# Reordering the junction of two attentions and the last batch of a fused cross-attention kernel

**Profile.** One profiled execution on the slowest core, in us unless ns is written; L12 is line 12 of the kernel. 1 busy time (PEld: TensorE's weight loads), 2 busy tenths in 40 slices (PEclk: granted clock), 3 DMA queues, 4 the chain that ended last, 5 costly groups with the idle time before them and its releaser, 6 DMA issues.

```text
span 631.3 us, 11446 instructions
## 1 busy us (share of the span) xinstructions
PE 565.3 (90%) x4361; PEld 365.7 (58%) x4361; DVE 471.6 (75%) x923; ACT 335.6 (53%) x655; POOL 368.7 (58%) x280
## 2 busy tenths in 40 slices
PE   8769999989999999797788989989899998989884
PEld 7435555555656554465445656667576665756563
DVE  4876889898988899986787868757676785865343
ACT  2516556556555554664157665665666465644420
POOL 5035575656666667733567768584775749575320
PEclk9969999999999999999999999989899898999997
DMA  3643404040403130122264544435354344234000
GB/s 116 137 122 102 130 28 110 15 123 4 121 17 108 31 93 2 50 69 80 49 162 97 149 98 102 113 80 135 76 133 98 77 120 97 62 86 99 1 0 16
DMA packets 20376, 52.19 MB, mean 83 GB/s; under 512 B 6167, under 2 KB 10072, under 8 KB 20258
## 3 DMA queue, kind: packets, MB, share of 16 engines
q1 hardware_dynamic: 19888, 51.33, 31.5%
q10 hardware_dynamic: 434, 0.13, 0.1%
HBM read 16.42 MB, written 0.23 MB: 26 GB/s over the span
## 4 chain that ended last, share of the span: by engine, by line
PE 64%; DVE 13%; issue 8%; POOL 7%; ACT 3%; DMA 2%; SPq 2%; POOLq 0%; DVEq 0%; ACTq 0%
PE banks L1418 10%; PE banks L1211 7%; PE banks L1171 7%; PE banks L1133 7%; PE banks L1404 6%; PE banks L1381 5%; POOL arena L982 4%; PE banks L1155 4%; PE banks L1114 4%; DVE arena L618 4%; PE banks L1117 3%; DVE arena L461 3%; PE banks L1428 2%; PE banks L1111 2%; PE banks L1202 2%
## 5 line engine op out<-in xcount | busy, mean ns | idle before, releaser
L618 DVE SCALAR_TENSOR_TENSOR arena<-banks,arena 128x500 f32<-128x500 f32 x192 | 129.9, 732 | 43.1 <-POOL arena L982 21.8
L461 DVE TENSOR_REDUCE arena<-banks 112x1 f32<-112x500 f32 x192 | 124.0, 674 | 30.2 <-PE banks L1133 29.4
L982 POOL TENSOR_TENSOR arena<-arena 128x1500 f32<-128x1500 f32 x32 | 99.3, 3104 | 43.4 <-DMA arena<-arena 42.0
L936 POOL TENSOR_TENSOR arena<-arena 125x896 f32<-125x896 f32 x48 | 100.5, 2093 | 33.5 <-ACT arena L1602 32.1
L1686 ACT ACTIVATE arena<-banks 125x448 f32<-125x448 f32 (+1 forms) x112 | 58.0, 518 | 104.1 <-PE banks L1404 102.3
L1602 ACT ACTIVATE arena<-banks 125x896 f32<-125x896 f32 x96 | 87.6, 914 | 13.2 <-PE banks L1155 12.3
L1418 PE MATMUL banks<-arena 125*128 125x224 f32 x360 | 91.4, 366 | 0.0
L627 DVE TENSOR_REDUCE arena<-banks 120x2 f32<-120x1500 f32 (+1 forms) x32 | 56.9, 1778 | 32.7 <-PE banks L1381 22.2
L1211 PE MATMUL banks<-arena,wk_hi 128*128 128x500 f16 x192 | 58.8, 389 | 16.3 <-DVE arena L618 15.6
L1133 PE MATMUL banks<-arena 96*112 96x500 f16 x192 | 71.3, 401 | 1.7 <-DVE arena L461 0.8
L1404 PEld LDWEIGHTS banks<-ident,arena 120*125 120x125 f32 (+1 forms) x416 | 59.4, 188 | 21.3 <-issue 10.4
(11 more groups left out here) (193 smaller groups left out, 843.2 us busy)
## 6 DMA issues: line engine op xcount, KB each, us to landing
arena<-arena SPq DMA_DIRECT2D x128, 187.5 KB, 3.4
arena<-arena SPq DMA_DIRECT2D x96, 93.8 KB, 2.2
ctx_nat<-in_ctx SPq DMA_DIRECT2D x8, 672.0 KB
ctx_nat<-in_ctx SPq DMA_DIRECT2D x5, 750.0 KB
arena<-in_ctx SPq DMA_DIRECT2D x2, 750.0 KB
ctx_nat<-in_ctx SPq DMA_DIRECT2D x3, 250.0 KB
arena<-arena SPq DMA_DIRECT2D x2, 375.0 KB, 9.5
arena<-in_cos SPq DMA_DIRECT2D x1, 750.0 KB, 4.2
```

Source lines behind the costliest of these rows:

```text
L461: dve.tensor_reduce(max3[0:112, k // 3, k % 3:k % 3 + 1], bank[0:112, 0:NB], AX.X, ALU.max)\
L618: ins = dve.scalar_tensor_tensor(out=to, in0=bank, scalar=kb[:, a:a + 1], in1=table_j[:, cols_j], op0=ALU.add, op1=ALU.mult)
L936: pool.tensor_tensor(psum[0:KP], pt[0][0:KP] if k == 1 else psum[0:KP], pt[c % RING_P][0:KP], ALU.add).then_inc(pooled, 1)
L982: pool.tensor_tensor(kr[b.s][:, a, 0:S], kr[b.s][:, a, 0:S], us[a % 2], ALU.add)\
```

**Old kernel.**

- median of 3 runs: 636.99 us (635.81 to 637.71)
- profiled execution: 633.11 us, span 631.3 us
- TensorE busy: 565.3 us (90%)
- VectorE busy: 471.6 us (75%)
- GpSimd / ScalarE busy: 368.7 / 335.6 us (58% / 53%)
- chain that ended last: TensorE 64%, VectorE 13%, issue 8%, GpSimd 7%
- TensorE in 302 to 313 us: busy 7.54 of 11.00 us
- TensorE in 313 to 332 us: busy 16.72 of 19.00 us, granted clock 0.91
- TensorE in 577 to 600 us: busy 20.14 of 23.00 us
- TensorE in 600 to 621 us: busy 17.24 of 21.00 us
- TensorE in 621 to 631.3 us: busy 3.07 of 10.30 us, granted clock 0.67

**Task.**

```python
x = x + tanh(g_xattn[0]) * attn0(layernorm(x), ctx, ctx)          # 16 heads of depth 8, softmax, biases
x = x + tanh(g_ffn[0])   * ffn0(layernorm(x))                     # weights rounded to -1, 0, 1; relu; 128 -> 512 -> 128
# attn1: keys and values from the 1500 context rows and the 56 latents, 8 heads of depth 64
ln = layer_norm(layernorm(x), gamma_l, beta_l); xn = layer_norm(ctx, gamma_x, beta_x)
q = ln @ Wq * 64 ** -0.5;  k = concat(rope(xn @ Wk), ln @ Wk);  v = concat(xn @ Wv, ln @ Wv)
x = x + tanh(g_xattn[1]) * (softmax(q k^T) v) @ Wo
# ffn1: tokens and weight rounded to 8-bit steps, product, scales, bias
x = x + tanh(g_ffn[1]) * linear8(layernorm(x))
```

**Patch.** The last batch: "O" (the output projection) and the norm behind it move ahead of the third and fourth score slots' use, the rounding is split off into `round_out`, "R", "Y", "L" and "W0" move, and ScalarE's list takes the exponentials E2 and E3 ahead of copies. The junction: pieces K00, K02 and K10 are issued at other places among the products, rotations of pair 1 come earlier on VectorE, the last third of the context's low halves is written beside the second norm, half of the strip swaps of pairs 0 and 1 are issued by ScalarE, the sum of pair 1 is done in two halves with the first scores waiting for the first half only, and ten transposes are put ahead of these scores. The other uses of the slot positions are renamed to match.

```diff
 START_WAIT = [0, 0, 0, 3, 3, 3, 6, 6, 6, 7, 8, 9]
-XHAT_AT = {2: [0], 3: [1], 4: [2], 5: [3], 6: [4], 7: [5], 8: [6], 9: [7], 10: [8, 9], 11: [10, 11]}
+XHAT_AT = {2: [0], 3: [1], 4: [2], 5: [3], 6: [4], 7: [5], 8: [6], 9: [7], 10: [8, 9], 11: [10]}
 USES = [place[c] for c in range(NC) for place in (PRE, POST) if c in place]
...
-END = [["S1", "V0", "V1", "T00", "P0", "P1", "T01", "P2", "P3", "T02", "V2", "V3", "S2", "P4", "P5", "T10", "P6",
-        "P7", "T11", "P8", "P9", "T12", "S3", "P10", "P11", "T13", "R", "P12"],
-       ["T20", "O", "T21", "P0", "P1", "T22", "P2", "P3", "P4", "P5", "T30", "P6", "P7", "T31", "P8", "P9", "Y",
-        "T32", "P10", "P11", "T33", "R", "P12", "Q0", "Q1", "Q2", "L", "Q3", "Q4", "Q5", "Q6", "Q7", "Q8", "W0", "Q9",
-        "R2", "Q10", "Q11", "Q12"]]
-ACT_END = [["T00", "T01", "E1", "T02", "A0", "T10", "T11", "E2", "T12", "T13", "R"],
-           ["T20", "E3", "T21", "A1", "T22", "T30", "T31", "T32", "T33", "R", "R2"]]
+END = [["S1", "V0", "V1", "T00", "P0", "P1", "T01", "P2", "P3", "T02", "V2", "V3", "S2", "O", "T10", "P4", "P5",
+        "T11", "P6", "P7", "R", "P8", "P9", "T12", "S3", "P10", "P11", "T13", "P12"],
+       ["T20", "P0", "P1", "T21", "P2", "P3", "T22", "P4", "R", "P5", "P6", "T30", "P7", "P8", "T31", "P9", "P10",
+        "T32", "Y", "P11", "T33", "P12", "Q0", "Q1", "L", "Q2", "Q3", "Q4", "Q5", "Q6", "W0", "Q7", "Q8", "R2", "Q9",
+        "Q10", "Q11", "Q12"]]
+ACT_END = [["T00", "T01", "E1", "T02", "A0", "T10", "E2", "T11", "R", "T12", "T13", "E3"],
+           ["T20", "T21", "T22", "R", "A1", "T30", "T31", "T32", "T33", "R2"]]
 DONE = 3
...
             k = [w for w in slots if w[0] in "TR"].index(what)
-            if slots is EARLY:
+            if slots is EARLY or slots is END[0]:
                 return k if b.first else TURNS * b.n - 1 + k
...
                 round_clip(raw[:, w, :], amax[:, 4 + w:5 + w], -1.0, 1.0, (None, "wq")[w])
-                x_lo_c(Batch(0, 0), w)
+                if w == 0:
+                    x_lo_c(Batch(0, 0), 0)
             normalise_a(batch_a_of(B - 1))
-            x_lo_c(Batch(0, 0), 2)
+            x_lo_c(Batch(0, 0), 1)
...
-            def tokens_out(k, name, bank, beside=None):
+            def tokens_out(k, name, bank):
...
                                               scalar=tg[0:112, 1:2], in1=tok[:, cut, :], op0=ALU.mult, op1=ALU.add))
-                norm_tokens(3 + k, tok, tiles=tiles, beside=beside)
+                norm_tokens(3 + k, tok, tiles=tiles)
+
+            def round_out(k):
+
+                tiles = tiles_out[k]
+                cut = slice(tiles[0], tiles[-1] + 1)
+                n = len(tiles)
                 low, high = amax[0:112, cut], amax[0:112, T + tiles[0]:T + tiles[-1] + 1]
...
             residual(banks[:, 4, :], 0)
-            norm_tokens(1, tok, "nrm1")
+            norm_tokens(1, tok, "nrm1", beside=lambda: x_lo_c(first, 2))
             dve.wait_ge(rope_in, 2 * SEG)
...
             rotate_c(first, 0, 2)
+            rotate_c(first, 1, 0)
             dve.wait_ge(pe_part, part["ffn0"])
...
-            norm_tokens(2, tok, "nrm2", twice=True, beside=lambda: rotate_c(first, 1, 0))
-            rotate_c(first, 1, 1)
+            norm_tokens(2, tok, "nrm2", twice=True, beside=lambda: rotate_c(first, 1, 1))
+            rotate_c(first, 1, 2)
             dve.wait_ge(pe_part, part["tok2"])
...
                  "nrm_t2")
-            rotate_c(first, 1, 2)
             for j in range(2):
...
             max_c(b, 2)
+            tokens_out(0, "proj1", ring[0])
             max_c(b, 3)
-            finish_c(o, 1, turn_at(b, EARLY, "R"))
-            tokens_out(0, "proj1", ring[0])
+            finish_c(o, 1, turn_at(b, END[0], "R"))
+            round_out(0)
             clip_out(0, "tok3", ring[0])
-            finish_c(b, 0, turn_at(b, LATE, "R"))
+            finish_c(b, 0, turn_at(b, END[1], "R"))
             put_out(0, "lin", ring[0])
...
             tick(dve.tensor_copy(hid_out[1][:, 0:2, :], ring[0][:, 0:224].rearrange("p (a q) -> p a q", a=2)), "w0")
-            finish_c(b, 1, turn_at(b, LATE, "R") + 1, ring[1])
+            finish_c(b, 1, turn_at(b, END[1], "R2"), ring[1])
...
             tokens_out(1, "proj2", banks[:, 5, :])
+            round_out(1)
             clip_out(1, "tok4", banks[:, 6, :])
...
                 sp.wait_ge(rot_done, NP1 * NJ * b.n + NJ * (a + 1))
-                for q in range(4):
+
+                for q in range(2 if b.first and a < 2 else 4):
                     p = q ^ 1
...
             add_c(first, 0)
-            add_c(first, 1)
+
+            pool.wait_ge(us_in[1], 4 * SEG)
+            pool.tensor_tensor(kr[0][:, 1, 0:HK], kr[0][:, 1, 0:HK], us[1][:, 0:HK], ALU.add).then_inc(half_added, 1)
+            pool.tensor_tensor(kr[0][:, 1, HK:S], kr[0][:, 1, HK:S], us[1][:, HK:S], ALU.add).then_inc(add_done, 1)
...
             early_c(Batch(B // 2 - 1, 1))
+            powers(3, DONE)
             late_c(Batch(B // 2 - 1, 1), left=False)
-            powers(3, DONE)
             merge_c(Batch(B // 2 - 1, 1), 0)
...
             prep_c(first, "X2")
-            prep_c(first, "K00")
             keep_busy(5, 14)
...
             pe.matmul(misc[:, D:2 * D], ones[:], raw[:, 2, D:2 * D], start=True, stop=True).then_inc(pe_part, 1)
+            prep_c(first, "K00")
             prep_c(first, "K01")
-            keep_busy(5, 14)
+            keep_busy(5, 10)
             transpose_tokens(banks[:, 5, :], 1).then_inc(pe_part, 1)
...
                           start=True, stop=True).then_inc(pe_part, 1)
-            prep_c(first, "K02")
+                if f == 1:
+                    prep_c(first, "K02")
             for f in range(NF):
...
                     mm.then_inc(pe_part, 1)
-                elif f == 1:
+                elif f == 0:
                     prep_c(first, "K10")
...
                 w = HALF_W[half]
-                pe.wait_ge(add_done, NP1 * b.n + 2 * g + 2)
+                if b.first and u == 0:
+                    pe.wait_ge(add_done, 1)
+                    pe.wait_ge(half_added, 1)
+                else:
+                    pe.wait_ge(add_done, NP1 * b.n + 2 * g + 2)
                 pe.wait_ge(exp1_done, NP1 * b.n + u)
...
             pe.wait_ge(b_act, NF + NP1)
+            keep_busy(5, 10)
             scores_c(first, 0)
...
                         xhat_c(Batch(0, 0), [v])
-                    if not left and c in (7, 11):
-                        x_c(Batch(0, 0), c // 4 - 1)
+                    if not left and c == 7:
+                        x_c(Batch(0, 0), 0)
                 prepare(b, POST.get(NC - 1), left)
...
+            xhat_c(first, [NC - 1])
+            x_c(first, 1)
             x_c(first, 2)
...
                                bias=cols[:, 3 + f:4 + f]).then_inc(b_act, 1)
+            def swap_rest(a):
+                act.wait_ge(rot_done, NJ * (a + 1))
+                for q in range(2, 4):
+                    p = q ^ 1
+                    act.dma_start(us[a][32 * q:32 * q + 32, :], ux[a][32 * p:32 * p + 32, :]).then_inc(us_in[a], SEG)
+
+            swap_rest(0)
             xhat_c(Batch(0, 1), range(NC // 2, NC))
+            swap_rest(1)
             for a in range(NP1):
...
```

More of the change, by code:

```diff
@@ L317, in build @@
         ring_full, rot_done = sem("ring_full"), sem("rot_done")
-        add_done, merged = sem("add_done"), sem("merged")
+        add_done, merged, half_added = sem("add_done"), sem("merged"), sem("half_added")
         s_done, smax_done, exp1_done = sem("s_done"), sem("smax_done"), sem("exp1_done")
@@ L1022, in weigh_c @@
                     p = Batch(b.i - 1 + b.s, 1 - b.s)
-                    pool.wait_ge(t_free, turn_at(b, EARLY, "R") + 1 if g else turn_at(p, LATE, "R") + 1)
+                    pool.wait_ge(t_free, turn_at(b, END[0] if b.n == B - 1 else EARLY, "R") + 1 if g
+                                 else turn_at(p, LATE, "R") + 1)
                 pool.tensor_tensor(wdiag[g][0:ROWS], sel[0:ROWS].unsqueeze(1).broadcast_to([ROWS, 4, 2 * Q]),
@@ L1492, in sum_last @@
                 if c in (0, 6, 8, 10, 12):
-                    pe.wait_ge(t_free, turn_at(b, LATE, "T22" if c == 0 else f"T3{(c - 6) // 2}") + 1)
+                    pe.wait_ge(t_free, turn_at(b, END[1], "T22" if c == 0 else f"T3{(c - 6) // 2}") + 1)
                 mm = pe.matmul(ring[1][:, (c >= NC // 2) * QUAD:((c >= NC // 2) + 1) * QUAD],
@@ L1502, in _ @@
                 h, summed = (1, o) if half == 0 else (0, b)
-                of = (EARLY, LATE)[half]
                 for what in slots:
@@ L1507, in _ @@
                     elif what[0] == "T":
-                        turn(b, int(what[1]), int(what[2]), turn_at(b, of, what))
+                        turn(b, int(what[1]), int(what[2]), turn_at(b, slots, what))
                     elif what[0] == "P":
                         sum_c(summed, h, int(what[1:]),
-                              (turn_at(b, EARLY, "T13") if half else turn_at(o, LATE, "T33")) + 1)
```

(9 more changed lines are left out.)

**Outcome.** Change in run time: -0.67%.

The changed kernel took 632.89 us (median of 8 runs, 628.86 to 634.97), the kernel before 636.86 us (median of 8, 635.37 to 638.08). The ratio is 0.9933, 95% interval 0.9912 to 0.9954: 4.3 us faster, 2.9 to 5.6. The forecast was 5.9.

The account below looks back on a forecast made before the run. TensorE, busy 90% of the span, was taken as the bound, so only its idle time at the junction and last batch could come back: 637.0 - 3.2 (junction) - 2.7 (last batch) = 631.1 us, range 628.0 to 635.0.

Parts of the forecast that it names:

- The first scores come 2.4 us sooner, and at the full clock: Junction: first scores start at 310.8 in place of 313.25 us, a gain of 2.4, part of the 3.2 us term.
- Two queues bring the strips 1 to 2 us sooner: Junction, pair 1's strip swaps: halving the issues of each queue saves an estimated 1 to 2 us before GpSimd's sum.
- TensorE's arrival, with its ten transposes, sets the gain: Junction: half sum ready near 308 us; TensorE arrives at 309.7 plus ten transposes (1.1 us), so scores start at 310.8.
- The batches that follow are bound by TensorE and keep the shift: Batches behind the junction: bound by TensorE, they keep the junction's whole gain, a term of 3.2 us.
- The clock's 0.74 us comes back: Junction's first scores: without the long idle they take 1.49 us instead of 2.23, giving 0.74 us of the 3.2.
- The last batch gives 2.7 us: Last batch: TensorE's idle of 7.0 us partly filled, less a new wait of about 1.7 us; term 2.7 us.
- The waits of 1.13 and 2.39 us: Last batch: TensorE's waits of the fourth scores for exponentials (1.13 us) and for the rounded tokens (2.39 us) go.
- the small waits: Last batch: TensorE's small idle pieces, about 1.2 us together, mostly go.
- The new wait for the exponentials: Last batch: turn T21 and first sums wait about 1.7 us for VectorE's maximum and exponentials behind the fourth scores.
- The tail stays: End of the kernel: the tail of 11 us behind the last sum is the same.

**Why the prediction held for the time, and where its sum was wrong.**

The forecast was 631.1 us, 5.9 faster; 632.89 was measured, 4.3 us faster by the ratio of 0.9933 (0.9912 to 0.9954), inside the range of 628 to 635. **The main cause of the gain is the last batch:** with its part of the change alone the kernel took 633.28 us, ratio 0.9957 (0.9927 to 0.9986), 2.7 us faster, and TensorE's idle time there fell from 5.83 to 3.12 us for the same work. **The reason that it isn't more is that a good part of the junction's gain was given back in the batches behind it:** with the junction's part alone the kernel took 635.52 us, ratio 0.9981 (0.9956 to 1.0006), 1.2 us faster and 2.8 at most, although its trace has the second scores of the first batch 3.4 us sooner. The intervals of the two parts overlap, so that the last batch's part is the larger rests on the middle values and on the traces.

How much was given back is known only roughly. The traces of the changed kernel and of the kernel before, single executions, have 3.57 us; the times of the whole change leave 1.6 (0.3 to 3.0) of the 5.9 that the two places gained in the trace.

Point by point:

- *The first scores come 2.4 us sooner, and at the full clock.* Right in size: 2.62 us, the 3.56 us of idle ahead of them gone, and 1.49 us for them in place of 2.23. By the second scores 3.43 us were gained, forecast 3.2, and that this agrees is partly luck. A wait of 0.75 us that the forecast didn't have stands behind the first scores, and the matmuls behind it, of which the forecast said nothing, took 0.90 us less at the full clock.
- *Two queues bring the strips 1 to 2 us sooner.* Wrong in size. From the last rotation to the sum it is 5.26 us with two queues, 5.47 with one and the rest of the change, 5.48 before, though with two queues the issuing was over 1 us sooner. The miss is hidden for two reasons: drawing the rotation forward gave 2.14 us, not the 1.38 forecast, since it skips the scaled copy of the normalised latents (0.73 us) too; and the first scores didn't start until TensorE was through with its transposes, 1.4 us behind the end of the half sum.
- *TensorE's arrival, with its ten transposes, sets the gain.* It sets when the first scores start, but not when the junction ends. Without the transposes the scores started 1.06 us sooner and the latents' keys, the next matmuls, at the same place (31.67 and 31.65 us behind the first residual). The path to them runs over VectorE: rotation, then the latents' cast and its split. The cast took 3.46 us before, beside GpSimd's sum that ended at 313.14, and ended at 313.39; after, it took 1.35 us and ended at 315.41, the sum at 315.15. It ends a quarter of a microsecond behind GpSimd's operation each time, and with one queue too, where it took 1.56 us. This agrees with what the Trainium skill says in "SBUF — State Buffer", section "Who interferes with whom": a cast can take the port pair that VectorE shares with GpSimd, and whichever comes second is blocked until the other's instruction ends.
- *The batches that follow are bound by TensorE and keep the shift.* **This is the step that failed.** In the traces they took 254.67 us before and 258.24 after. 0.3 us was lost at the third scores, 1.12 us in the wait of the second batch's first scores for the swapped strips, 1.60 us in an additional half-clock window of 3.4 us (granted clock 0.51, 12 matmuls in place of 26), and 0.5 us in small steps. The first of the large two is a collision: an instruction fetch of 16,384 bytes fell on the swap's last packets. With six transposes fewer, which moved the fetch from 19.4 to 25.4 us behind the second scores, that wait was gone; and of all eight traces the four with the fetch near 19 us have the loss, the four with it at 24 us or later don't.
- *The clock's 0.74 us comes back.* It did, where it was looked for, since the half-clock window that followed the long idle at the first scores (3.4 us at 0.51) was gone. But four of the five other traces with the new junction, and the changed kernel's own, have a window some 58 us behind the second scores that the two traces with the old junction don't have. In the changed kernel's trace it cost 1.60 us, about as much as the one at the first scores had (0.74 + 0.90). It stands behind an idle of 2.57 us on TensorE; the same idle is there in the kernel before and in the one with four transposes, and no window follows it there. The Trainium skill, "TensorE: Matmul & The Clock Gate", section "What's actually happening", has the low clock as the default that activity lifts. The windows here all stand behind idle stretches, which agrees with it, but not every such stretch has one behind it.
- *The last batch gives 2.7 us.* Right in the sum: 2.48 us in the trace, 2.7 by the time of this part alone. The waits of 1.13 and 2.39 us went, those for the keys' sum (now 0.95) and ahead of the last projection (1.27) stayed. Two terms missed and offset each other. Most of the small waits were to go, but they are 1.14 us in place of 1.21. The new wait for the exponentials was forecast as 1.7 us and is 0.23 + 0.83. With these exponentials behind the copy again the last batch took 38.43 us in place of 39.01, so drawing them ahead costs some 0.5 us in the trace. The times (ratio 0.9958 against 0.9933, intervals overlapping) don't show that gain.
- *The tail stays.* 11.15 and 11.19 us.

Open: what decides whether an idle stretch is followed by a half-clock window. An idle of 2.57 us was and wasn't; without the transposes 1.84 us at the junction wasn't, and 1.65 us some 18 us later, in the same trace, was. Open too: how often an execution that wasn't profiled has the collision or the window. The spread doesn't tell: the changed kernel's eight runs spread over 6.1 us and the eight of before over 2.7, but 26 executions of the kernel before, taken beside the later runs, over 6.5. The intervals of the changed kernel, of one queue and of no or four transposes overlap, so none of these is shown to be faster than it.

**What to carry to other kernels.**

Count a shift won early in the program as won only after looking at what lies behind it: an idle stretch, a transfer and an instruction fetch that just missed each other before can meet after, and here 3.4 us shrank to 1.2 by the middle value, at most 2.8. Filling waits near the end of the program, with no such stages behind to give it back, gave 2.5 us in the trace and 2.7 (0.9 to 4.6) in the time. When filler work is added to keep an engine's clock up, look whether the stage really waits for that engine, and remember that the filler can also move the instruction fetches.

**What the runs showed of the hardware that was not expected.**

- An instruction packet (16,384 bytes, 1.35 us) held up the last two packets of a strip swap by over a microsecond, and a sum and TensorE behind it; six transposes fewer in TensorE's program moved the fetch by 6.1 us.
- Splitting four swaps over two issuing engines brought the data only 0.2 us sooner (5.26 against 5.47 us), though the last issue ended 1 us sooner (1.42 against 2.4 us).
- At a steady pace of one batch in about 37.5 us, TensorE had one window of 3.4 us at half the clock in each batch from 92 to 96 us behind the second scores on, at the same place of the batch, where TensorE idles 2.06 to 2.57 us for VectorE's rotation, while one batch earlier the kernel before has that idle without the window.
- GpSimd's sum of 128x1500 took 3.34 us; in two halves it took 1.78 + 1.78.
